# Rows of 2 KB for x and the result, more TensorE fillers in one gap of the norms, and the drive read ahead of the sigmoid

## The edit

Three things are changed. In x and the result a partition now holds four consecutive tokens, so that a partition's row in DRAM is one run of 4 x 512 B = 2 KB where it was four runs of 512 B, 1 KB apart. Partitions 0 to 63 then hold the first four of the 8 tokens of each segment and partitions 64 to 127 the last four, and `place(k)` tells where step k of a segment stands in the columns: 0, 2, 4, 6, 1, 3, 5, 7. Behind the projection in the iteration `b = 4` of the norms stand 9 fillers instead of 4. VectorE reads each projection bank for the drive first, and ScalarE takes its sigmoid once the drive is written; TensorE's first seed waits for both drives and one sigmoid, its second for both sigmoids.

The loops cut out of the diff are those of the branch that runs further sweeps if the third changed a result; there the loops over k become plain Python loops with `place(k)`, and the helper `by_step` goes.

```diff
@@ -302,8 +302,8 @@
         out_dma = sem("out_dma")
 
         HALF = P // 2
-        x_halves = x.rearrange("b (s j h) d -> b h s j d", j=NT, h=2)
-        out_halves = out.rearrange("b (s j h) d -> b h s j d", j=NT, h=2)
+        x_halves = x.rearrange("b (s h j) d -> b h s j d", j=NT, h=2)
+        out_halves = out.rearrange("b (s h j) d -> b h s j d", j=NT, h=2)
         gu_view = gate_up[0:E_R].rearrange("(pair e2) (gu i) h -> e2 gu i pair h", e2=2, gu=2)
         kept_w = nc.dram_tensor("kept_w", [2, E_R + 1, 512], F32, kind="Internal").ap()
         N_SETUP_CONST = 11
@@ -325,9 +325,9 @@
 
             return t.rearrange("p (g s) -> p g s", g=GROUPS)
 
-        def by_step(t):
-
-            return t.rearrange("p (g o s) -> p g o s", g=GROUPS, o=1)
+        def place(k):
+
+            return 2 * (k % NT) + k // NT
 
         def row(k, b):
 
@@ -636,6 +636,7 @@
             act.wait_ge(small_done, 1)
             for g in range(GROUPS):
                 act.wait_ge(proj_done, g + 1)
+                act.wait_ge(drive_out, g + 1)
                 a.activation(delta[:, g * T:(g + 1) * T], bank[:, PROJ_B[g], :], ACT.Sigmoid,
                              bias=small_rep[:, S + P:S + P + 1]).then_inc(delta_out, 1)
 
@@ -643,7 +644,7 @@
             for n in range(SWEEP_STEPS):
                 k = n % SEG_LEN
                 act.wait_ge(step_mm, n + 1)
-                a.activation(H4[:, :, k, :], by_group(bank[:, SCAN[n % 2], 0:COLS]), ACT.Tanh).then_inc(step_h, 1)
+                a.activation(H4[:, :, place(k), :], by_group(bank[:, SCAN[n % 2], 0:COLS]), ACT.Tanh).then_inc(step_h, 1)
                 if n > 0:
                     kind, m = SIDE_WORK[n - 1]
                     act.wait_ge(side_mm, n)
...
@@ -889,7 +890,7 @@
             done.then_inc(z2_done, 1)
 
             for g in range(GROUPS):
-                dve.wait_ge(delta_out, g + 1)
+                dve.wait_ge(proj_done, g + 1)
                 v.tensor_scalar(drive[:, g * T:(g + 1) * T], bank[:, PROJ_B[g], :], small_rep[:, S + P:S + P + 1],
                                 None, ALU.add).then_inc(drive_out, 1)
 
@@ -908,13 +909,13 @@
                 k = n % SEG_LEN
                 dve.wait_ge(step_h, n + 1)
                 if k < SEG_LEN - 1:
-                    v.tensor_tensor(by_group(h_in[:, :]), H4[:, :, k, :], delta4[:, :, k + 1, :], ALU.mult).then_inc(step_in, 1)
+                    v.tensor_tensor(by_group(h_in[:, :]), H4[:, :, place(k), :], delta4[:, :, place(k + 1), :], ALU.mult).then_inc(step_in, 1)
                 elif n < SWEEP_STEPS - 1:
                     first_in(h_in0).then_inc(step_in, 1)
                     if n >= SWEEP_STEPS - SEG_LEN - 1:
-                        v.tensor_copy(by_group(ends[:, :]), H4[:, :, k, :])
+                        v.tensor_copy(by_group(ends[:, :]), H4[:, :, place(k), :])
                 else:
-                    chain(v.tensor_tensor(by_group(differ[:, :]), H4[:, :, k, :], by_group(ends[:, :]), ALU.not_equal))
+                    chain(v.tensor_tensor(by_group(differ[:, :]), H4[:, :, place(k), :], by_group(ends[:, :]), ALU.not_equal))
                     v.tensor_reduce(differ_p[:, :], differ[:, :], AX, ALU.max).then_inc(step_in, 1)
                 if n == N_WEIGHTS + 2:
                     v.tensor_tensor(c_batch[:, :, :].rearrange("p (b4 g) d -> p b4 g d", g=GROUPS),
...
@@ -1237,7 +1238,7 @@
                 if b:
                     project(b - 1)
                     if b < B - 3:
-                        keep_warm(bank[:, ROWS_B[0], :], 4)
+                        keep_warm(bank[:, ROWS_B[0], :], 4 if b < B - 4 else 9)
             project(B - 1)
             keep_warm(bank[:, ROWS_B[0], :], 4)
 
@@ -1276,15 +1277,17 @@
 
             pe.wait_ge(bg_done, 1)
             pe.wait_ge(drive_out, GROUPS)
-            pe.wait_ge(delta_out, GROUPS)
+            pe.wait_ge(delta_out, 1)
             a_all = a_block[:, :, :, :].rearrange("p b w s -> p (b w s)")
             seed(by_group(bank[:, SCAN[0], 0:COLS]), drive4[:, :, 0, :], True).then_inc(step_mm, 1)
             for n in range(1, SWEEP_STEPS):
                 k = n % SEG_LEN
                 dst = bank[:, SCAN[n % 2], 0:COLS]
+                if n == 1:
+                    pe.wait_ge(delta_out, GROUPS)
                 if n <= N_WEIGHTS:
                     keep_warm(bank[:, SCAN[n % 2], :], 1, 256)
-                seed(by_group(dst), drive4[:, :, k, :], False)
+                seed(by_group(dst), drive4[:, :, place(k), :], False)
                 side(n - 1)
                 pe.wait_ge(step_in, n)
                 mm(dst, a_all, (h_in if k else h_in0)[:, :], start=False, stop=True).then_inc(step_mm, 1)
...
```

More of the change, by code:

```diff
@@ L667, in _ @@
                 with act.Fori(0, SEGS - SWEEPS) as s:
-                    with act.Fori(0, SEG_LEN) as k:
+                    for k in range(SEG_LEN):
                         act.wait_ge(more_mm, s * SEG_LEN + k + 1)
-                        a.activation(H4[:, :, bass.ds(k, 1), :], by_step(bank[:, SCAN[0], 0:COLS]), ACT.Tanh).then_inc(more_h, 1)
+                        a.activation(H4[:, :, place(k), :], by_group(bank[:, SCAN[0], 0:COLS]), ACT.Tanh).then_inc(more_h, 1)
             def prepare_z(n):
@@ L941, in _ @@
                     v.memset(h_in[:, 0:COLS:SEGS], 0.0).then_inc(more_in, 1)
-                    with dve.Fori(0, SEG_LEN - 1) as k:
+                    for k in range(SEG_LEN - 1):
                         dve.wait_ge(more_h, s * SEG_LEN + k + 1)
-                        v.tensor_tensor(by_step(h_in[:, :]), H4[:, :, bass.ds(k, 1), :], delta4[:, :, bass.ds(k + 1, 1), :],
+                        v.tensor_tensor(by_group(h_in[:, :]), H4[:, :, place(k), :], delta4[:, :, place(k + 1), :],
                                         ALU.mult).then_inc(more_in, 1)
@@ L1304, in _ @@
                 with pe.Fori(0, SEGS - SWEEPS) as s:
-                    with pe.Fori(0, SEG_LEN) as k:
+                    for k in range(SEG_LEN):
                         pe.wait_ge(more_in, s * SEG_LEN + k + 1)
-                        seed(by_step(bank[:, SCAN[0], 0:COLS]), drive4[:, :, bass.ds(k, 1), :], False)
+                        seed(by_group(bank[:, SCAN[0], 0:COLS]), drive4[:, :, place(k), :], False)
                         mm(bank[:, SCAN[0], 0:COLS], a_all, h_in[:, :],
```

## The computation

```python
h = layernorm(x) * (1 + ca) + sa                   # modulation by rows of silu(c) @ wmod
xn = layernorm(h) * ln_gamma + ln_beta
delta = sigmoid(xn @ w_delta + b_delta)            # 16 states
B_t = xn @ w_in + b_in                             # the "drive"
gate = sigmoid(xn @ w_gate + b_gate)
def step(h, inp):
    d_t, b_t = inp
    h_new = tanh(h * d_t @ A + b_t)
    return (h_new, h_new)
hs = lax.scan(step, 0, (delta, B_t))               # over the 512 tokens
x = x + ga * ((hs @ C) * gate + h)
h = layernorm(x) * (1 + cb) + sb
x = x + gb * experts(h)                            # top 6 of 40 scores; 32 experts and 8 that pass h on
```

## Where the time went without the edit

| | us, or a share |
|---|---|
| median of 3 runs | 397.47 (396.7 to 398.3) |
| the profiled execution, its own time | 396.4 |
| its span in the trace | 394.7 |
| busy: TensorE / VectorE / ScalarE / GpSimd | 373.1 / 284.8 / 246.6 / 248.9 |
| mean granted clock of TensorE | 0.979 |
| granted clock, 41 to 42 us of the span | 0.50 |
| load of a 128 KB half batch of x, issue to landing, median, on SyncE's queue / ScalarE's queue | 4.7 / 5.6 |
| store of a 128 KB half batch of the result, issue to landing, median | 2.5 |

### Profiler output for the unedited kernel

How to read it: one execution, slowest core, us unless ns; L and a number is a source line. 1 busy time by engine, 2 the same in 40 slices (tenths; PEclk the granted TensorE clock), 3 DMA queues, 4 the chain that set the end, 5 groups by cost and what they waited for, 6 DMA issues and landing times.

```text
span 394.7 us, 6207 instructions
## 1 busy us (share of the span) xinstructions
PE 373.1 (95%) x1778; PEld 290.4 (74%) x1778; DVE 284.8 (72%) x767; ACT 246.6 (62%) x466; POOL 248.9 (63%) x285
## 2 busy tenths in 40 slices
PE   8566899999999999999999999999999999999994
PEld 5432487766886888887888888788888887888882
DVE  3999467257679779866976696779569866967663
ACT  3798665446655864857566667557764757555551
POOL 4688756532557766865785677657656865666562
PEclk9969899999899999999999999999999999999998
DMA  8991000000590894596179319913981498189401
GB/s 203 164 192 32 1 0 2 2 0 9 189 204 10 181 214 92 115 220 126 27 179 213 69 37 224 210 20 93 219 177 28 105 191 165 33 184 210 87 1 29
DMA packets 33931, 43.96 MB, mean 111 GB/s; under 512 B 2845, under 2 KB 16352, under 8 KB 33896
## 3 DMA queue, kind: packets, MB, share of 16 engines
q1 hardware_dynamic: 31704, 42.50, 51.5%
q10 hardware_dynamic: 2192, 1.05, 1.3%
HBM read 40.90 MB, written 2.64 MB: 110 GB/s over the span
## 4 chain that ended last, share of the span: by engine, by line
PE 79%; DVE 8%; ACT 3%; issue 3%; POOL 2%; POOLq 0%; DVEq 0%; ACTq 0%
PE bank L1356 22%; PE bank L1358 21%; PE bank L1357 21%; PE bank L1273 2%; PE bank L1290 2%; DVE stats L766 2%; PE bank L1340 1%; PE bank L1247 1%; PE bank L1267 1%; PE bank L1252 1%; PE bank L1227 1%; DVE gu_raw L1079 1%; PE bank L1376 1%; DVE h_all L813 1%; PE bank L1331 1%
## 5 line engine op out<-in xcount | busy, mean ns | idle before, releaser
L547 POOL TENSOR_TENSOR act_lo<-gu_raw,act_hi 128x512 fp32r<-128x512 f32 x127 | 164.7, 1303 | 101.9 <-ACT act_hi L703 94.8
L1065 DVE TENSOR_TENSOR bank<-gu_raw,bank 128x512 f32<-128x512 f32 x128 | 88.4, 692 | 65.5 <-ACT gu_raw L710 38.4
L703 ACT ACTIVATE act_hi<-gu_raw 128x512 fp32r<-128x512 f32 x128 | 80.4, 628 | 54.2 <-DVE gu_raw L1079 50.9
L710 ACT ACTIVATE gu_raw<-bank 128x512 f32<-128x512 f32 x128 | 75.4, 589 | 49.9 <-PE bank L1358 49.5
L1356 PE MATMUL bank<-h_hi,w_hi 128*128 128x512 f32 x256 | 105.3, 411 | 0.9 <-DVE gu_raw L1079 0.8
L1358 PE MATMUL bank<-h_hi,w_lo 128*128 128x512 f32 x256 | 101.9, 398 | 0.0
L1357 PE MATMUL bank<-h_lo,w_hi 128*128 128x512 f32 x256 | 101.8, 398 | 0.0
L1356 PEld LDWEIGHTS bank<-h_hi,w_hi 128*128 128x128 f32 x256 | 48.5, 189 | 13.8 <-DVE gu_raw L1079 1.9
L1358 PEld LDWEIGHTS bank<-h_hi,w_lo 128*128 128x128 f32 x256 | 48.4, 189 | 11.7
L1357 PEld LDWEIGHTS bank<-h_lo,w_hi 128*128 128x128 f32 x256 | 48.5, 189 | 9.9
L1356 PE MATMUL bank<-act_hi,w_hi 128*128 128x512 f32 x128 | 51.1, 399 | 0.1
(11 more groups left out here) (165 smaller groups left out, 515.3 us busy)
## 6 DMA issues: line engine op xcount, KB each, us to landing
scan_in<-kept_w SPq DMA_DIRECT2D x16, 512.0 KB, 13.7
route_own<-kept_w SPq DMA_DIRECT2D x16, 512.0 KB, 14.1
x_all<-kept_w SPq DMA_DIRECT2D x14, 512.0 KB, 6.0
rows_room<-kept_w SPq DMA_DIRECT2D x14, 512.0 KB, 10.8
gu_raw<-_L_ffn_gate_up_proj_dram SPq DMA_DIRECT2D x4, 512.0 KB, 9.9
rows_room<-kept_w SPq DMA_DIRECT2D x8, 256.0 KB, 7.5
out_dram<-dn_raw SPq DMA_DIRECT2D x16, 128.0 KB, 2.5
x_all<-in_L_attn_x_dram SPq DMA_DIRECT2D x8, 128.0 KB, 4.7
```

Of the source, the lines that this page charges most:

```text
L547: g.tensor_tensor(act_lo[:, p % 4, :], act4[:, p % 4, :], act_hi[:, p % 4, :].bitcast(F32), ALU.subtract).then_inc(lo_done, 1)
L703: a.activation(act_hi[:, slot, :], act4[:, slot, :], ACT.Identity).then_inc(hi_done, 1)
L710: a.activation(silu_g[:, p % 2, :], bank[:, GATE_B[p % 2], :], ACT.Silu).then_inc(silu_done, 1)
L1065: v.tensor_tensor(bank[:, UP_B[p % 4], :], silu_g[:, p % 2, :], bank[:, UP_B[p % 4], :], ALU.mult).then_inc(gated_done, 1)
```

## Measured

Run time stayed within half a per cent, down by 0.43%.

The changed kernel takes 394.95 us (median of 10 runs, 394.38 to 396.14) where the kernel before took 397.39 us on the same chips (median of 10, 395.0 to 398.58). The ratio is 0.9957, with a 95% interval of 0.9939 to 0.9975, so it is faster by 1.7 us, between 1.0 and 2.4. The medians lie further apart than that; the kernel before spreads over 3.6 us. The profiled execution took 394.68 us, with a span of 393.0 us (394.7 before) and a mean granted clock of 0.983 (0.979 before).

What follows compares the result with a forecast made beforehand. From about 104 us on TensorE is busy almost without a break and left as it is, so early gains pass on. Terms 0.6 (x) + 0.2 (store) + 0.6 (fillers) + 0.3 (drive) = 1.7 us, giving 395.7 us, between 394.1 and 397.2.

Steps and rivals of the forecast that it cites:

- x, size and cap: At the start: first two batches land about 1.2 us earlier with 2 KB rows; VectorE's modulation copy caps the gain at 0.6 us.
- The store: At the kernel's end: of the last store's exposed 2.5 us from issue to landing, perhaps 0.2 us goes.
- The drive ahead of the sigmoid: Before the scan: first seed starts some 0.7 us sooner, but the second step still waits for the sigmoid; 0.3 us counted.
- The fillers, the second step that missed: Ahead of the last three transposes: five more fillers keep the clock; the chain to the last projection shortens about 0.6 us.
- The danger named ahead: Fillers move the clock's drop to another gap; with x no sooner and drive saving nothing, about 399.5 us; slower had 0.06.

## Looking back

### Why the prediction was right, with two steps that missed

**The outcome.** 395.7 us was forecast, 1.7 us less than before (397.47 - 1.7 is 395.8; the last tenth is a slip). The ratio measured says 1.7 us less (interval 1.0 to 2.4), and the median of the changed kernel was 394.95 us. By the traces the largest single cause is that x reaches SBUF sooner with rows of 2 KB. Four traces with rows of 2 KB start the first statistics at 6.44, 6.76, 6.78 and 7.05 us (mean 6.76), four with rows of 512 B at 7.20, 7.26, 7.30 and 7.49 us (mean 7.31): 0.55 us. The two groups don't overlap, but their nearest members are only 0.15 us apart, and two of the four early starts (6.44 and 6.76) come from a chip on which no kernel with rows of 512 B was traced; on the other chip of the experiments the layout alone gives 6.78 against 7.26 to 7.49. The head start arrives whole at the scan: from the first statistics to the scan's first product it took 42.72 us before and 42.80 with the layout alone, 42.08 in the changed kernel and 42.08 with its rows of 512 B put back. The timed runs point the same way: with the rows of 512 B put back into the changed kernel the gain was 0.9 us, where the changed kernel has 1.7 us in one comparison and 1.3 us in the other, each against the kernel before on its own chip; the intervals overlap. Made one at a time, the layout gained 0.5 us (-0.3 to 1.3), the nine fillers 0.9 us (-0.1 to 1.9) and the order of the drive 0.4 us (-0.4 to 1.1). So the timed runs can't rank the parts; the traces carry this, not the times.

**x, size and cap.** The prediction took x to land 1.2 us sooner and capped the gain at 0.6 us, because VectorE's copy of the modulation needed TensorE products that ended at 10.10 us. Both numbers failed, against each other. The load is 0.55 us sooner, not 1.2, a figure that no trace gives. And the cap never bound: in all eight traces the copy starts 3.54 or 3.55 us behind the first statistics. In the changed kernel those products ended at 7.92 us, because the sixteen products ahead of them took 2.05 us and not 3.71, and the trace with the earliest start, 0.76 us ahead of the kernel before, still kept all of it (42.07 us to the first product). A bound read from one execution had a slow stretch of TensorE in it; no trace with rows of 2 KB had that stretch, so what the cap would do then isn't shown. That 0.6 us was forecast and 0.55 came is luck: one number was too large and the other cut it back. VectorE was also taken to be nearly full until the norms end at 47 us; it was busy for 4.0 of the 5 us up to 42 us and 1.3 of the 5 us behind, and the head start arrives at the scan all the same.

The load is sooner in small part because issuing is shorter: eight half batches on SyncE's queue took 5.26 us to issue before and 5.05 changed, and the two on ScalarE's queue that the first statistics need were issued by 2.86 us before and by 2.75 changed, 0.11 us sooner. The rest goes with packets that take less of the DMA engines' time. That they are the cause is argued, not isolated, and no run separates the length of a piece from its place in DRAM. The profile's part on the queues, before and changed (packets, MB, share of 16 engines' span):

```profile
q10 hardware_dynamic: 2192, 1.05, 1.3%
```

```profile
q10 hardware_dynamic: 656, 1.05, 1.0%
```

That queue carries half of x: the same bytes took 0.013 x 16 x 394.7 = 82 us of engine time in pieces of 512 B and 0.010 x 16 x 393.0 = 63 us in pieces of 2 KB, as far as the two rounded shares tell. Over the first 20 us that queue took 24.5 to 27.6% of the 16 engines' time in the four traces with rows of 512 B and 18.9 to 20.3% in the four with rows of 2 KB, so the difference isn't rounding. The Trainium skill, page "DMA: Bandwidth & Descriptors", under "Specifications", puts the smallest transfer for line rate at 512 B; by that rule x would land no sooner, and these eight traces and the shares stand against it. The same page of the Trainium skill, under "Why small descriptors are slow (HBM only)", states a fixed cost of about 3 cycles for each packet, beside one beat for each 32 bytes. An estimate by it is 4 x (16 + 3) = 76 cycles against 64 + 3 = 67, 12% less. The traces bear out the direction; the two shares of the whole span make it 23%.

**The store.** 0.2 us was forecast for the last store. From its issue to the end it takes 3.30 to 3.37 us with rows of 2 KB and 3.45 to 3.54 with rows of 512 B, 0.16 us less in the mean. Of that, 0.08 us is the issue of the last two half batches (1.19 us before, 1.11 changed).

**The drive ahead of the sigmoid.** 0.3 us was forecast, and it is 0.30 us with that edit alone: from the start of the last fillers ahead of the scan to the scan's first product it took 2.69 us instead of 2.99. The reasoning held: counted from those fillers the first seed of the scan, which needs the drive, starts 0.71 us sooner, but TensorE's second step waits for the second sigmoid, which now comes later than the drive.

**The fillers, the second step that missed.** 0.6 us was forecast for keeping TensorE's clock in the last part of the norms with nine products on zeros in a gap that held four. With nine fillers in the long gap the granted clock was 1.00 from 40 to 42 us in all four traces, as forecast, but the stretch from the first statistics to the scan's first product was 0.31 us shorter with that edit alone (42.41 us against 42.72), not 0.6: much of TensorE's slow work there lay under waits that stay. With the fillers alone TensorE stood idle for 0.59 us for ScalarE ahead of the next transposes, where before they ran without a wait:

```profile
42.76 1.04 PE L1235 MATMUL bank<-ident,xn_all 128*128 128x128 f32 x4
```

The danger named ahead, that the fillers only move the clock's drop to another gap, didn't come: from 42 us to the scan's first product the clock stayed at 1.00. Nor was there something to win in every execution. With four fillers and a gap of 2.08 us the clock fell in two traces (to 0.50 to 0.56 at 40 to 42 us) and held in two, at the same gap. The two in which it fell take the sigmoid first, the two in which it held take the drive first. That edit acts only from 45 us on, behind this gap, so I take the split for chance, but four traces can't show it. If it is chance, the part is worth 0.3 us in some executions and nothing in others. Over the timed runs the mean granted clock was 0.982 to 0.985 in the four sets with nine fillers and 0.978 to 0.982 in the five with four, which speaks for the fillers. But taking the five fillers out of the changed kernel moved the ratio from 0.9967 (0.9942 to 0.9992) to 0.9968 (0.9949 to 0.9987), which is no difference. That fillers hold the clock there is likely, then, but not shown. The Trainium skill, page "TensorE: Matmul & The Clock Gate", under "What's actually happening", calls the number of matmuls that run before the clock rises "run-variable"; the page states it of the rise, and the two and two traces suggest the same of the fall.

**What one pair of traces told wrong.** The spans of before and changed differ by 1.7 us, the forecast exactly, and that is partly luck. From the scan's first product to the last store's issue only the places of the scan's columns were changed, yet the kernel before needed 341.26 us and the changed one 340.51; the clock fell at 98 us in the one and not in the other. A second trace of the changed kernel had the drop and needed 341.52 us. Over the eight traces that stretch ran from 340.51 to 344.37 us with no tie to the edits; the worst had VectorE waiting 3.6 us for one load of routing weights. The same pair showed x only 0.15 us sooner, from which I had concluded that the rows bring nothing; three more traces with rows of 2 KB, at 6.44 to 6.78 us, speak against that.

**The sum.** By the traces the three parts are worth 0.55 + 0.16 (layout), 0.30 (drive) and 0 to 0.31 (fillers): 1.0 to 1.3 us. The timed runs say 1.7 (1.0 to 2.4) and, in a second comparison, 1.3 (0.3 to 2.3). What the traces lack against the forecast's 1.7 us is 0.3 to 0.6 us of the fillers' term, so that the timed 1.7 us meets it to the tenth is partly luck. Whether anything is left between 1.3 and 1.7 us can't be told at this spread.

### What to carry to other kernels

Where the first compute of a kernel waits for a load, longer contiguous rows for the same bytes are worth a look even at 512 B: here four times the length brought the first 512 KB of x, behind a table of 384 KB, 0.55 us sooner and the last store 0.16 us. The head start was passed on whole up to the scan's first product; what lies behind scatters by 3.9 us, too much to follow it further. With parts of 0.3 us in a kernel whose executions spread by 3 us, count from one fixed event to the next in several traces, and don't read a difference behind the last changed instruction as the change's.

### What was not expected of the hardware

- The granted clock fell behind the same gap of 2.08 to 2.09 us, with the same work ahead of it, in two of four traces. Around 98 to 102 us it fell in six of eight.
- The granted clock stood at 0.50 from 20 or 22 us to 26 us in all eight traces, and its fall and rise differ by nearly 3 us between them. The five traces with the drive first and the clock kept at 40 us need 42.07 to 42.10 us to the scan's first product all the same, so a longer slow stretch there cost nothing.
- The slowest load of the second batch's routing weights landed 6.9 us after its issue in the trace of the changed kernel and 9.0 us in that of the drive order alone, with no edit near it, and VectorE then waited 3.6 us for it.
- Sixteen products of the setup took 3.71 us in three traces and 2.05 to 2.33 us in the five others, while the granted clock is given as 1.00 in all of them.
